# Transposed rows stored and reloaded as two parts, and the end of the second convolution reordered

## The diff under test

The store of a block's x1T takes both its parts from `src` as one transfer of 1 MB into a DRAM tensor laid out as parts; the fp32 copies into `outT` go. XT's chunks 0 to 6 are loaded straight into place, each as two transfers of 512 KB, without splitting: six of the first halves in steps 9 to 14 of the last block's stream, the others in `finish`. The parts of the last block are written into XT in place, and nothing of x1T is loaded in the attention. The banks of the turned tiles hold two tiles each with both their halves, so that a split needs two tiles and not four. In `finish` the last block's source is split into two slots of `adj_parts`, the projection terms of the source stand ahead of those of the sums, and the previous block's product with WA follows them in place of standing ahead. The last block's body is written out and no longer part of the loop.

The diff, with the renamed arguments, the small helpers and the removals in the attention left out:

```diff
@@ -88,8 +91,9 @@
         aggP = [ps("aggP0"), ps("aggP1")]
         projP = [ps("projP0"), ps("projP1")]
         turnP = [ps("turnP0"), ps("turnP1")]
-        tail_banks = aggP + projP
+        tailP = [ps("tailP0"), ps("tailP1")]
+        tail_banks = [bank[:, 0:D] for bank in aggP + tailP]
         tail_x1 = [x1[:, 0, :], x1[:, 1, :], src_raw[:, 0, 0:D], src_raw[:, 1, 0:D]]
...
@@ -140,10 +143,13 @@
             for j in range(STEPS):
                 stream(2, 1, j)
                 epilogue2(0, j)
-            with eng.Fori(2, NB) as b:
+            with eng.Fori(2, NB - 1) as b:
                 for j in range(STEPS):
                     stream(2, b, j)
                     epilogue2(b - 1, j)
+            for j in range(STEPS):
+                stream(2, NB - 1, j)
+                epilogue2(NB - 2, j)
             finish(NB - 1)
         def whole(layer, b):
...
@@ -157,6 +163,22 @@
         def later(e):
             return not is_static(e) or e >= 1
+        def final(layer, b):
+            return layer == 2 and is_static(b) and b == NB - 1
+        def turned_pair(r):
+            return turnP[r][:, :].rearrange("p (t f n) -> p f t n", t=2, f=FT)
+        def last_src(f):
+            return adj[:, f, :, :]
+        def x1T_parts(e):
+            return XT[:, :, :, (NB - 1) * CH:NB * CH] if is_static(e) and e == NB - 1 else src[:, :, :, :]
         block = ctx.enter_context(nc.Block())
...
@@ -203,18 +225,11 @@
                     sp.wait_ge(y_ready, n - 1)
                 load(xn[:, k % 2, :], x_rows, n).then_inc(rows_in[k % 2], 16)
-            def early(c):
-                sp.wait_ge(outT_out[2], 16 * (c + 1))
-                if c < RAW:
-                    sp.wait_ge(adj_lo, 4 * STEPS * NB - 2 * (RAW - 1 - c))
-                else:
-                    if c - RAW in POOL_EARLY:
-                        sp.wait_ge(xt_lo_pool, POOL_EARLY.index(c - RAW) + 1)
-                    else:
-                        sp.wait_ge(xt_lo, DVE_EARLY.index(c - RAW) + 1)
-                load(raw[:, c % RAW, :], x1T_dram, c).then_inc(xt_in[c % RAW], 16)
+            def xt_load(c, f):
+                sp.wait_ge(x1T_out, 16 * (c + 1))
+                sp.wait_ge(adj_used, 2 * STEPS * whole(2, NB - 1) + (2 * f + 1) * NB + c + 1)
+                sp.dma_start(XT[:, f, :, c * CH:(c + 1) * CH].bitcast(F32), x1T_dram[c, :, f, :, :]).then_inc(xt_in, 16)
             def epilogue2(e, j):
                 if is_static(e) and e == 0 and j == 2:
...
@@ -224,15 +239,23 @@
                     source(2, h1T_dram, e)
                 if j in (3, 5, 9, 11):
                     x_load(e, (3, 5, 9, 11).index(j))
+                if is_static(e) and e == NB - 2:
+                    if 9 <= j < 9 + NB - 2:
+                        xt_load(j - 9, 0)
+                    if j == 12:
+                        source(2, h1T_dram, e + 1)
+                    if j == 14:
+                        x_load(e + 1, 0)
+                        x_load(e + 1, 1)
             def finish(e):
-                source(2, h1T_dram, e)
-                for c in range(RAW):
-                    early(c)
-                for k in range(TPB):
-                    x_load(e, k)
-                for c in range(RAW, EARLY):
-                    early(c)
+                for c in range(NB - 2):
+                    xt_load(c, 1)
+                xt_load(NB - 2, 0)
+                xt_load(NB - 2, 1)
+                x_load(e, 2)
+                x_load(e, 3)
+                sp.wait_ge(xt_in, 16 * FT * (NB - 1))
             walk(sp, stream, epilogue1, epilogue2, finish)
...
@@ -347,6 +359,7 @@
                     act.wait_ge(src_in[2], 16 * (e + 1))
                     if later(e):
                         act.wait_ge(att_done, 2 * e)
+                        act.wait_ge(x1T_out, 16 * e)
                     copy(src[:, :, HI, :], src_raw[:, :, :]).then_inc(src_hi[2], 1)
                 if j in (7, 9, 11, 13):
                     k = (j - 7) // 2
...
@@ -355,64 +368,49 @@
                     store(x1_dram, n, x1[:, k % 2, :]).then_inc(x1_out[k % 2], 16)
                 transposed(e, j)
-            def made_high(w):
-                for r in range(2):
+            def made_high(w, parts=range(2), banks=projP):
+                for r in parts:
                     act.wait_ge(att_done, 2 * w + r + 1)
                     copy(X[:, ds(TPB * w + 2 * r, 2), HI, :],
-                         projP[r][:, :].rearrange("p (t n) -> p t n", t=2)).then_inc(made_hi[2], 1)
+                         banks[r][:, :].rearrange("p (t n) -> p t n", t=2)).then_inc(made_hi[2], 1)
             def transposed(e, j):
                 if j == 13:
-                    act.wait_ge(turn_done[2], TPB * e + TPB)
-                    act.wait_ge(proj_done[2], TPB * e + TPB)
-                    for f in range(FT):
-                        copy(src[:, f, HI, :], turnP[f][:, :]).then_inc(x1T_hi, 1)
-                if j in (14, 15):
-                    f = j - 14
-                    act.wait_ge(x1T_lo, 2 * e + f + 1)
-                    if later(e):
-                        act.wait_ge(outT_out[2], 16 * e)
-                    else:
-                        act.wait_ge(outT_out[1], 16 * NB)
-                    copy(outT[:, f, :], turnP[f][:, :]).then_inc(outT_ready[2], 1)
+                    for r in range(2):
+                        transposed_high(e, r)
                 if j == 15:
-                    act.wait_ge(outT_ready[2], 2 * e + 2)
-                    store(x1T_dram, e, outT[:, :, :].rearrange("p f n -> p (f n)")).then_inc(outT_out[2], 16)
+                    act.wait_ge(x1T_lo, 2 * e + 2)
+                    act.dma_start(x1T_dram[ds(e, 1), :, :, :, :].rearrange("o p f h n -> (o p) f h n"),
+                                  src[:, :, :, :].bitcast(F32)).then_inc(x1T_out, 16)
+            def transposed_high(e, r):
+                act.wait_ge(turn_done[2], TPB * e + 2 * r + 2)
+                act.wait_ge(proj_done[2], TPB * e + TPB)
+                copy(by_tile(x1T_parts(e)[:, :, HI, r * D:(r + 1) * D]), turned_pair(r)).then_inc(x1T_hi, 1)
             def finish(e):
-                def early(c):
-                    act.wait_ge(adj_used, 4 * STEPS * NB)
-                    act.wait_ge(xt_in[c % RAW], 16 * (c // RAW + 1))
-                    copy(XT[:, :, HI, c * CH:(c + 1) * CH], raw[:, c % RAW, :].rearrange("p (f n) -> p f n", f=FT))\
-                        .then_inc(xt_hi, 1)
                 def x1_store(k):
                     act.wait_ge(x1_ready, TPB * e + k + 1)
                     store(x1_dram, TPB * e + k, tail_x1[k]).then_inc(x1_out[k % 2], 16)
+                act.wait_ge(src_in[2], 16 * (e + 1))
+                act.wait_ge(adj_used, 4 * STEPS * NB - 2)
+                for f in range(FT):
+                    copy(last_src(f)[:, HI, :], src_raw[:, f, :]).then_inc(src_hi[2], 1)
                 sums(2, e, 0)
                 sums(2, e, 1)
-                early(0)
-                early(1)
-                act.wait_ge(src_in[2], 16 * (e + 1))
-                act.wait_ge(att_done, 2 * e)
-                for f in range(FT):
-                    copy(src[:, f, HI, :], src_raw[:, f, :]).then_inc(src_hi[2], 1)
-                made_high(e - 1)
-                early(2)
-                early(3)
+                made_high(e - 1, [0])
                 x1_store(0)
-                early(4)
-                for k in range(1, TPB):
-                    x1_store(k)
-                for j in range(13, STEPS):
-                    transposed(e, j)
-                early(5)
-                early(6)
-                made_high(e)
+                x1_store(1)
+                made_high(e - 1, [1])
+                transposed_high(e, 0)
+                x1_store(2)
+                transposed_high(e, 1)
+                x1_store(3)
+                made_high(e, range(2), aggP)
             walk(act, stream, epilogue1, epilogue2, finish)
-            act.wait_ge(outT_out[2], 16 * NB)
             for s in range(2):
                 act.wait_ge(x1_out[s], 16 * NT // 2)
...
@@ -519,36 +517,29 @@
                 nc.vector.tensor_scalar(x1[:, s, :] if own is None else own, y[:, s, :], mv[:, s, 0:1], rstd[:, s, :],
                                         ALU.subtract, ALU.mult).then_inc(x1_ready, 1)
-            def transposed_low(e, f):
-                dve.wait_ge(x1T_hi, 2 * e + f + 1)
-                low(src[:, f, LO, :], turnP[f][:, :], src[:, f, HI, :]).then_inc(x1T_lo, 1)
+            def transposed_low(e, r):
+                at = slice(r * D, (r + 1) * D)
+                dve.wait_ge(x1T_hi, 2 * e + r + 1)
+                low(by_tile(x1T_parts(e)[:, :, LO, at]), turned_pair(r), by_tile(x1T_parts(e)[:, :, HI, at]))\
+                    .then_inc(x1T_lo, 1)
             def finish(e):
-                def early(c):
-                    at = slice(c * CH, (c + 1) * CH)
-                    dve.wait_ge(xt_hi, c + 1)
```

(143 more changed lines are left out.)

## The program it belongs to

```python
def _gc_layer(x, adj, W):
    support = adj @ x
    return jnp.concatenate([x, support], axis=1) @ W

h = jax.nn.relu(_gc_layer(x, adj, W1))
h = jax.nn.relu(_gc_layer(h, adj, W2))
x = _layernorm(x + h)

S = adj + jnp.eye(n)
h = x @ W
scores = jnp.where(S > 0, h @ U @ h.T, -jnp.inf)
att = softmax(scores) * (S > 0)
x = _layernorm(x + (S * att) @ h)
```

## Where the time went without the edit

| | before |
|---|---|
| time, median of 3 runs | 1675.44 us |
| time of the profiled execution | 1674.9 us |
| its span | 1673.1 us |
| TensorE matmul (PE) busy | 1638.2 us (98%) |
| VectorE (DVE) busy | 1039.5 us (62%) |
| ScalarE (ACT) busy | 746.5 us (45%) |
| GpSimd (POOL) busy | 547.9 us (33%) |
| DMA, mean over the span | 186 GB/s |
| moved by DMA | 310.72 MB |

### Its profile

The page is one execution under the profiler, slowest core; times in us unless marked ns, Lnnn a source line. Parts: engine busy times, 40 slices in busy tenths (PEclk is TensorE's granted clock), DMA queues, the critical chain, the costliest instruction groups (busy, mean ns, idle before and its releaser), DMA issues. The chain is left out here.

```text
span 1673.1 us, 28351 instructions
## 1 busy us (share of the span) xinstructions
PE 1638.2 (98%) x8288; PEld 1372.8 (82%) x8288; DVE 1039.5 (62%) x2488; ACT 746.5 (45%) x1462; POOL 547.9 (33%) x481
## 2 busy tenths in 40 slices
PE   8999999999999999999979999999999999999997
PEld 6888888888888888888867888888888888888876
DVE  5555445555466666566666766666766666766665
ACT  5554444455444444444424444444443443444343
POOL 0000000000000000000126666666766766766663
PEclk9999999999999999999999999999999999999999
DMA  7665555565555655565555555555555555555551
GB/s 285 223 201 188 179 198 176 187 204 189 201 185 209 207 193 190 191 208 194 173 193 160 173 181 175 179 179 185 174 183 176 174 184 183 176 176 184 174 177 61
DMA packets 170684, 310.72 MB, mean 186 GB/s; under 512 B 18960, under 2 KB 98832, under 8 KB 170640
## 3 DMA queue, kind: packets, MB, share of 16 engines
q1 hardware_dynamic: 163728, 297.61, 54.7%
q10 hardware_dynamic: 6912, 12.59, 2.0%
HBM read 260.83 MB, written 49.28 MB: 185 GB/s over the span
## 5 line engine op out<-in xcount | busy, mean ns | idle before, releaser
L423 DVE TENSOR_TENSOR adj_parts<-adj_raw,adj_parts 128x512 fp32r<-128x512 f32 x512 | 349.9, 691 | 305.2 <-ACT adj_parts L275 304.6
L275 ACT ACTIVATE adj_parts<-adj_raw 128x512 fp32r<-128x512 f32 x512 | 320.8, 631 | 389.9 <-PE aggP L561 380.8
L932 POOL TENSOR_TENSOR pm<-pm,adj 128x512 f32<-128x512 f32 x252 | 334.8, 1346 | 65.3 <-ACT pm L1025 59.2
L252 POOL TENSOR_TENSOR rstd<-veps,neg_half 128x1 f32<-128x1 f32 x32 | 18.0, 563 | 802.9 <-DVE veps L506 802.9
L1128 DVE CUSTOM_DVE_ANT_0 pm<-scoreP,bias 128x512 f32<-128x512 f32 x256 | 176.3, 689 | 165.5 <-PE scoreP L1238 165.5
L1015 ACT ACTIVATE turned<-turn_att 128x512 fp32r<-128x512 f32 x124 | 74.4, 600 | 376.8 <-PE turn_att L1280 376.8
L937 POOL TENSOR_TENSOR flip_parts<-flip_raw,flip_parts 128x512 fp32r<-128x512 f32 x124 | 162.0, 1307 | 203.2 <-ACT flip_parts L1031 200.1
L1025 ACT ACTIVATE pm<-pm,nmax 128x512 f32<-128x512 f32 x256 | 182.0, 714 | 82.5 <-DVE nmax L1137 82.5
L559 PE MATMUL aggP<-adj_parts,node_x 128*128 128x512 f32 x512 | 201.5, 394 | 7.9 <-DVE adj_parts L423 7.9
L1236 PE MATMUL scoreP<-node_h,q 128*128 128x512 f32 x512 | 202.6, 396 | 1.2 <-DVE q L1073 1.2
L559 PE MATMUL aggP<-adj_parts,node_h 128*128 128x512 f32 x512 | 202.3, 395 | 0.0
(11 more groups left out here) (146 smaller groups left out, 2679.2 us busy)
## 6 DMA issues: line engine op xcount, KB each, us to landing
adj_raw<-adjT SPq DMA_DIRECT2D x256, 512.0 KB, 3.4
adj<-adjN SPq DMA_DIRECT2D x128, 512.0 KB, 4.2
zd<-adj SPq DMA_DIRECT2D x124, 256.0 KB, 2.2
flip_raw<-zd SPq DMA_DIRECT2D x496, 64.0 KB, 2.0
src_raw<-xT SPq DMA_DIRECT2D x8, 512.0 KB, 4.1
h1T<-outT ACTq DMA_DIRECT2D x8, 512.0 KB, 3.5
src_raw<-h1T SPq DMA_DIRECT2D x8, 512.0 KB, 5.2
rows<-x_rows SPq DMA_DIRECT2D x32, 128.0 KB, 3.8
```

Of the source, the lines that this page charges most:

```text
L275: return nc.scalar.activation(out, value, ACT.Copy)
L423: return nc.vector.tensor_tensor(out, value, high.bitcast(F32), ALU.subtract)
L932: return nc.gpsimd.tensor_tensor(pm[:, slot(a), :], pm[:, slot(a), :], adj[:, a, :], ALU.mult)
```

## Timing with the edit

New time over old: 0.9982, so close to no change.

| | before | after |
|---|---|---|
| time, median (12 runs each, lowest to highest) | 1674.99 us (1672.98 to 1676.27) | 1671.35 us (1669.68 to 1673.78) |
| time of the profiled execution, its span | 1674.9 us, 1673.1 us | 1673.26 us, 1671.5 us |
| TensorE matmul / VectorE / ScalarE busy | 1638.2 / 1039.5 / 746.5 us | 1640.1 / 1028.5 / 731.6 us |
| moved by DMA, mean | 310.72 MB, 186 GB/s | 317.06 MB, 190 GB/s |
| attention's first matmul | 852.61 us | 849.73 us |

The ratio is 0.9982, 95% interval [0.9975, 0.999]: 3.6 us faster, where 9.5 us were forecast.

The account below looks back on a forecast made before the run. TensorE, busy for 98% of the span, was taken to bound both parts. First add 5.0 us earlier, one split replacing a 4 us wait, and full clock: attention at 842.8 instead of 852.6, 9.5 us off, 1666.0 us, range 1663.3 to 1670.5.

Parts of the forecast that it names:

- The first projection waits only for the sums' low part, and the first add starts near 829.5: Last block's end: projection waits only for the sums' remaining part (828.4); first add near 829.5, 5.0 us earlier.
- The chain of the four tiles keeps its 7.3 us and ends near 836.8: Last block's four row tiles, first add to last tile normalised: still 7.3 us, ending near 836.8.
- The product with WA starts near 838, at full clock, and takes 2.9 us: Last product before the attention: starts near 838 instead of 846.4, at full clock, and ends near 841.
- 1.7 us from there to the attention: Copy, subtraction and end of the program part after the last product: 1.7 us, to 842.8 instead of 852.6.
- Nothing is added behind the attention's start: The attention from its first matmul on: the forecast had no term for added time there.
- The doubled traffic is covered by the four buffers: Reloads during and after the stream: 7.3 MB, 22 us, covered by buffers; fully uncovered, a loss of about 12 us.

## Review

### Why the prediction was wrong

The change was forecast to take 9.5 us off and took 3.6 us off (1674.99 to 1671.35 us). The main cause of the missing gain: the x rows of the last block's third and fourth tile came late. Their loads stood in the sync engine's program behind the reload of chunk 6 (the last chunk of x1T that is read back from DRAM), which waits for the landing of the last x1T store. VectorE stood 5.87 us for them, and behind TensorE's hole the granted clock was 0.50. With the rows loaded early into memory of their own, and nothing else changed, the kernel took 1665.59 us instead of 1671.35 us, and the attention began at 842.63 us instead of 849.73 us.

Step by step:

- *The first projection waits only for the sums' low part, and the first add starts near 829.5.* Right: 829.48 us, 5.05 us earlier than before.
- *The chain of the four tiles keeps its 7.3 us and ends near 836.8.* This step failed. It took 13.3 us, from 829.48 to 842.74. The 7.3 us were read from a kernel in which VectorE never waited for these rows; the change moved their loads behind a wait for a store, and the forecast carried the chain over without asking when its other input would be issued. With the rows in time it took 7.5 us and ended at 836.94.
- *The product with WA starts near 838, at full clock, and takes 2.9 us.* It started at 843.49 and took 4.6 us (to 847.77 + 0.28), with a granted clock of 0.50 over 840 to 845; in the kernel before it had taken 4.55 us. This was a consequence of the late rows: with the hole filled it started at 837.84 and took 3.1 us at a clock of 1.00. The Trainium skill, "TensorE: Matmul & The Clock Gate", Part 1, says that TensorE's clock has a level of 1.2 GHz when it has been idle and one of 2.4 GHz when it is kept busy; the trace agrees, matmuls 0.21 us apart behind the hole and 0.12 us apart later in the same product.
- *1.7 us from there to the attention.* Right: 1.68 us in both kernels.
- *Nothing is added behind the attention's start.* The sum had no term for it, and 1.28 us came there (821.8 us from the attention's first matmul to the end of the span, 820.5 us before). One wait of TensorE near the end, 2.02 us instead of 0.56 us, is larger by 1.46 us; it follows a VectorE instruction that took 1.51 us instead of 0.42 us. Why it did is open.
- *The doubled traffic is covered by the four buffers.* Right for the stream: TensorE was busy for all 62 us from 764 to 826, with the DMA engines at 263 GB/s instead of 203. But the traffic was weighed only against the stream and as a total. What it hit was one small transfer whose turn came late. Six loads of 512 KB, issued just before, stretched the landing of the last x1T store (8.8 us; 3.9 us with these loads moved behind the rows), and the rows' loads, 128 KB each, waited behind it.

The terms close in the profiled executions. Between the changed kernel and the one with the rows in their own memory the attention's start moved by 849.73 - 842.63 = 7.10 us: 5.80 us at the chain's end (842.74 - 836.94), 1.45 us in the product (4.56 - 3.11), and 0.15 us the other way between the two. The times of these two executions differ by as much (1673.26 - 1666.16), the medians by 5.76 us. The forecast had put the attention's start at 842.8 us and the time at 1666.0 us; with that one wait away they were 842.63 us and 1665.59 us. So what the reordering is worth at the attention's start was sized rightly (9.98 us against 9.8 us), and the wait that it put in its place was not seen. That the time comes so close to 1666.0 is partly luck, as the attention's own 1.3 us more were not in the sum: the profiled execution was 8.7 us faster than that of the kernel before, the median 9.6 us.

A smaller part stays open. With the six loads behind the rows the store landed in time, yet the kernel took 1671.68 us, as the loads then held the end of the part and the clock fell behind that hole. With the rows only moved ahead of chunk 6 it took 1669.27 us. In the profiled executions these two were 2.65 us and 4.92 us faster than the changed kernel, which is what their traces add up to; by the medians they were 0.3 us slower and 2.1 us faster. The profiled execution of the changed kernel was one of its longer ones (1673.26 us, median 1671.35 us), and what the others did at this place no trace shows.

### What to carry to other kernels

An engine that issues transfers does so in the order of its program, so a wait put in front of one transfer is a wait for all behind it: here two loads of 128 KB stood behind a wait of 5.9 us for a store that they had nothing to do with, and moving them ahead of it took VectorE's wait from 5.87 to 1.80 us. When a change gives such an engine a new wait, list what stands behind it and when each is needed; small loads go ahead of it, or into memory that is free early. A chain's duration read from a trace holds only as long as all its inputs come as early as they did there, so each input's issue is to be placed anew before the duration is carried over.

### What the runs showed of the hardware that was not expected

- One store of 1 MB landed in 3.9 us with no load of 512 KB beside it and in 8.8 us beside six of them. In three earlier blocks of the changed kernel it took 7.4, 8.7 and 9.1 us beside the stream of adj, where the store of 512 KB before had taken 6.7 and 7.1 us in two blocks.
- In two runs TensorE's standing cost more than its length. Behind 4.41 us of standing at the attention's start the clock was 0.55 from 845 to 850, the first score matmuls followed each other every 0.43 us instead of every 0.23 us, and the whole rest of the kernel took 824.0 us against 821.8 us behind a hole of 1.68 us. With the rows moved ahead of chunk 6, waits of 1.33, 0.42 and 0.25 us in a row came ahead of a product at the low clock (4.5 us); with two waits of 0.42 and 0.40 us the clock stayed at 1.00 and the product took 3.1 us.
- Near the end of the attention the last VectorE instruction `bias<-adj` took 1.50 to 1.51 us in all four kernels with the change and 0.42 us, which is the rule, in the one before; TensorE's wait behind it was 2.02 us instead of 0.56 us. The change edits the attention only in its first steps, and the cause was not tried.
- Executions of one kernel differ with the clock that they were granted. Of the 12 of the changed kernel the five with a mean granted clock of 0.996 took 1671.15 to 1673.78 us, and the seven with 0.997 or 0.998 took 1669.68 to 1671.60 us.
